# Row sums of a layer norm: from one VectorE reduction to six halving additions on GpSimd, in a graph-attention kernel

## The chip, the cores and the metric

The kernel runs on one core of a Trainium2 chip. The metric is device time of one launch in microseconds (us), lower is better. Three runs of the kernel before took 812.49, 812.71 and 813.79 us; the median is 812.71 us. Engines are called by their short names: PE is TensorE (matmuls), PEld its weight load, DVE is VectorE, ACT is ScalarE, POOL is GpSimd, SP is the engine whose queue issues most DMAs.

## The reference

There are eight independent graphs of N = 1500 nodes with F = 64 features, and one graph-attention layer with four heads of 16 features, followed by a residual and a layer norm over the 64 features of a node:

```python
feats = einsum('bnf,hfo->bhno', h, kernel)
f_self = einsum('bnf,hfd->hbnd', h, attention_kernel)
f_other = einsum('bnf,hfd->hbdn', h, attention_kernel_2)
scores = einsum('hbnd,hbdm->hbnm', f_self, f_other)
masked = a * scores                                  # a is 0 or 1
masked = where(masked >= 0, masked, 0.2 * masked) / sqrt(16)
masked = masked + where(a == 0, -1e9, 0)
attn = softmax(masked, axis=-1) * where(a == 0, 0, 1)
node = relu(einsum('bhnm,bhmo->bhno', attn, feats) + bias)
y = x + concat_heads(node)                           # (8, 1500, 64)
out = (y - mean(y, -1)) / sqrt(var(y, -1) + 1e-5)
```

The change touches only the last line: the two sums over the 64 features of a row, and the first step of the inverse root.

## The kernel before

**Tiling.** The 1500 nodes of a graph are padded to 12 tiles of 128 (`NT`). A graph is called a batch. A batch is worked in three stages (`NS`); a stage holds four tiles of rows, 512 columns of the transposed score matrix (476 in the last stage). A stage has 12 column tiles times 4 heads = 48 units (`SV`), so a batch has 144 units, and the eight batches 1152.

**One unit** goes round three engines. PE makes scores into one of six PSUM banks `z` (L563); DVE clamps them and multiplies by the mask, in place (L886, `relu_mask`); PE adds the score a second time on top (L563 again, called lift); ACT takes the exponential into `probs` (L794). PE multiplies `probs` with the values into `numer` (L600), in half blocks, so that per two units PE does four L563 matmuls and eight L600 matmuls.

**Beside the units.** In the first stage of a batch (stage 0) PE also prepares the next batch in the bank `misc`: transposes of x (L491), projections (L498), values (L504). In stage 1 DVE makes norms of them (L826 to L842), from which a flag says whether the batch is safe for the plain path. The last batch prepares nothing.

**The end of a stage** is finished during the next one. PE transposes the numerators (L538), ACT copies them to `sums`, and DVE and POOL alternate. DVE does `finish`: step 1 and 2 are the denominator and its reciprocal (L893, L897), step 3 sums the 64 features of each row for the mean (L900, `TENSOR_REDUCE`), step 4 does so for the squares (L903). POOL does `y_step` 0 to 3 (divide, bias, relu, residual: L406, L410, L415, L417), and `center` (scale the sum to a mean L425, subtract L429, square L432). All of these work on 128 partitions x 256 elements, four tiles of rows by 64 features; the results of the sums are 128 x 4. Where all three stages of a batch are through, `inverse_root` makes the seed of the inverse root in three DVE steps (L911, L913, L916), and POOL refines it in twelve small steps (`refine`, L443 to L449) and scales the rows (`scale_rows`, L453).

**Who sets the order.** Each engine has a program written out by hand, in order, with semaphores between them. DVE's extra work is placed by unit number within a stage: `FINISH_AT = (None, 16, 18, 34, 44)` puts finish steps 1 to 4 at units 16, 18, 34 and 44, and `ROOT_AT = 62` puts the seed steps behind units 62, 63 and 64 of a batch. POOL's is placed by column tile: masks for the next stage by `MASKS_AT` (L372: turns the adjacency rows into bits), `split` of the projections by `SPLITS_AT`, `y_step` at column tiles 5 and 6, `center` at 9. POOL doesn't follow the units; it runs down its list and stops only at a semaphore. The masks that POOL makes are turned by DMA transposes that SP issues, in the order of SP's own queue, and DVE needs the turned masks at the start of a stage.

The last stage of the last batch is finished behind all loops, by `finish` and `inverse_root` on DVE with POOL between.

Of the kernel before, what the change touches and what calls it, by code (L numbers as in the profile page):

```python
# [5 lines left out]
F32 = mybir.dt.float32  # L6
# [4 lines left out]
ALU = mybir.AluOpType  # L11
# [3 lines left out]
P = 128  # L15
# [4 lines left out]
SJ = 4  # L20
NS = NT // SJ
W = SJ * P
WIDTH = (W, W, N - 2 * W)
HF = H * D
# [15 lines left out]
EPS = 1e-5  # L40
# [15 lines left out]
SEED = 3  # L56
ROOT = 4 * ROOT_STEPS
NEWTON = NS + SEED - 1
# [28 lines left out]
OUT_AT = 12  # L87
NUMER_AT = 5
SUMS_AT = 9
FINISH_AT = (None, 16, 18, 34, 44)  # L90
Y_STEPS = 4
Y_AT = {5: (0, 1), 6: (2, 3)}
ROOT_AT = 62

MASKS_AT = ({0: 0, 1: 1, 2: 2, 3: 3}, {3: 0, 4: 1, 5: 2, 6: 3}, {1: 0, 2: 1, 3: 2, 4: 3})
SPLITS_AT = ({10: (0, 1), 11: (2,)}, {0: (3,), 1: (4,), 2: (5,)}, {})
REFINE_AT = {5: range(0, 4), 6: range(4, 8), 7: range(8, 12)}
SCALE_AT = 7
CENTER_AT = 9
ROOT_EVERY = 1  # L100

_USES = [n for _, n in sorted([(v, n) for n, v in enumerate(PREP_AT)]
                              + [(SV * k + OUT_AT, -1 - k) for k in range(NS)])]
# [5 lines left out]
def gat_layer(nc, x, adj, w_feat, w_self, w_other, bias, out):  # L109
    with ExitStack() as ctx:  # L110
        def sb(name, shape, dt):
            return ctx.enter_context(nc.sbuf_tensor(name, shape, dt))

        def sem(name):
            return ctx.enter_context(nc.semaphore(name))
# [26 lines left out]
        yb = sb("yb", [P, SJ, HF], F32)  # L142
        sq = sb("sq", [P, SJ, HF], F32)
        mean = sb("mean", [P, SJ], F32)
        cent = [sb(f"cent{p}", [P, NT, HF], F32) for p in range(2)]
        var = sb("var", [P, NT], F32)
        rstd = sb("rstd", [P, NT], F32)
        nwt = sb("nwt", [P, NT], F32)
        vs = sb("vs", [P, NT], F32)
# [35 lines left out]
        squared = sem("squared")  # L185
        epi = sem("epi")
        rden_ready = sem("rden_ready")
        y_steps = sem("y_steps")
        mean_ready = sem("mean_ready")
        mean_scaled = sem("mean_scaled")  # L190
        centered = sem("centered")
        newton = sem("newton")
        seeded = sem("seeded")
        refined = sem("refined")
        normed = sem("normed")
# [20 lines left out]
        def at(b, per, n):  # L216
            return b * per + n

        def use(b, n):

            return b * ROUNDS + (PREP_ROUNDS - 1 + n) + (b == 0 and n < OUT_PLACE[0])
# [134 lines left out]
        def _(pool):  # L356
# [43 lines left out]
            def y_step(k, b, st):  # L400
                buf, t0 = (b if st >= 0 else b - 1) % XB, st % NS * SJ
                heads = sums[:, :, 0:D]
                y = yb[:, :, :].rearrange("p j (h d) -> p (j h) d", d=D)
                if k == 0:
                    pool.wait_ge(rden_ready, at(b, NS, st + 1))
                    m = pool.tensor_tensor(heads, heads, rden[:, :].unsqueeze(2).broadcast_to([P, SJ * H, D]), ALU.mult)  # L406
                else:
                    pool.wait_ge(y_steps, at(b, Y_STEPS * NS, Y_STEPS * st + k))
                    if k == 1:
                        m = pool.tensor_tensor(sums[:, :, 0:D].rearrange("p (j h) d -> p j h d", h=H),  # L410
                                               sums[:, :, 0:D].rearrange("p (j h) d -> p j h d", h=H),
                                               bias_rep[:, :].rearrange("p (h d) -> p h d", d=D).unsqueeze(1)
                                               .broadcast_to([P, SJ, H, D]), ALU.add)
                    elif k == 2:
                        m = pool.tensor_scalar(heads, heads, 0.0, None, ALU.max)  # L415
                    else:
                        m = pool.tensor_tensor(y, heads, x_sb[buf][:, t0:t0 + SJ, :]  # L417
                                               .rearrange("p j (h d) -> p (j h) d", d=D), ALU.add)
                m.then_inc(y_steps, 1)

            def center(b, par, st):
                buf = par if st >= 0 else 1 - par
                rows = cent[buf][:, st % NS * SJ:(st % NS + 1) * SJ, :]
                pool.wait_ge(mean_ready, at(b, NS, st + 1))
                pool.tensor_scalar(mean[:, :], mean[:, :], 1.0 / HF, None, ALU.mult).then_inc(mean_scaled, 1)  # L425
                pool.wait_ge(mean_scaled, at(b, NS, st + 1))
                if st == 0:
                    pool.wait_ge(stored[par], (b - par) * 16 + 32)
                pool.tensor_tensor(rows, yb[:, :, :], mean[:, :].unsqueeze(2).broadcast_to([P, SJ, HF]),  # L429
                                   ALU.subtract).then_inc(centered, 1)  # L430
                pool.wait_ge(centered, at(b, NS, st + 1))
                pool.tensor_tensor(sq[:, :, :], rows, rows, ALU.mult).then_inc(squared, 1)  # L432
# [18 lines left out]
            def scale_rows(b, par):  # L451
                pool.wait_ge(refined, at(b, ROOT, ROOT))
                pool.tensor_tensor(cent[par][:, :, :], cent[par][:, :, :],  # L453
                                   rstd[:, :].unsqueeze(2).broadcast_to([P, NT, HF]), ALU.mult).then_inc(normed, 1)

            def batch(b, par, first=False, last=False):
                for st in range(NS):
                    for c in range(NT):
                        if c in MASKS_AT[st] and not (last and st == NS - 1):
                            make_mask(b, st + 1, MASKS_AT[st][c])  # L460
                        if c in SPLITS_AT[st] and not last:
                            for k in SPLITS_AT[st][c]:
                                if k == 0:

                                    for q in range(2):
                                        pool.wait_ge(parts_out[q], at(b, 16, 16))
                                    pool.wait_ge(misc_free, use(b, PREP_PLACE[PROJ_ROUNDS - 1]) + 1)
                                split(k, at(b, SPLITS, SPLITS))
                        if c in REFINE_AT and st == NS - 1 and not first:
                            refine(REFINE_AT[c], b - 1)  # L470
                        if c == SCALE_AT and st == NS - 1 and not first:
                            scale_rows(b - 1, 1 - par)
                        if c in Y_AT and not (first and st == 0):
                            for k in Y_AT[c]:
                                y_step(k, b, st - 1)
                        if c == CENTER_AT and not (first and st == 0):
                            center(b, par, st - 1)

            batches(batch)
            for k in range(Y_STEPS):  # L480
# [327 lines left out]
        def _(dve):  # L808
# [96 lines left out]
            def inverse_root(step, b):  # L905

                dve.wait_ge(newton, at(b, NEWTON, NS + step))
                if step == 0:

                    dve.wait_ge(normed, at(b, 1, 1))  # L910
                    nc.vector.tensor_scalar(vs[:, :], var[:, :], 1.0 / HF, EPS, ALU.mult, ALU.add).then_inc(newton, 1)  # L911
                elif step == 1:
                    nc.vector.tensor_scalar(nwt[:, :].bitcast(I32), vs[:, :].bitcast(I32), 1, None,  # L913
                                            ALU.logical_shift_right).then_inc(newton, 1)
                else:
                    nc.vector.tensor_scalar(rstd[:, :].bitcast(I32), nwt[:, :].bitcast(I32), -1.0, float(0x5F3759DF),  # L916
                                            ALU.mult, ALU.add).then_inc(seeded, 1)
# [15 lines left out]
            def units(b, par, first, last, large):  # L933
                if large:
                    large_scores(b)
                else:
                    dve.sem_inc(big_read, MAXIMA)
                    dve.sem_inc(big_max, MAXIMA + NT)
                    dve.sem_inc(big_parts, PARTS)
                for v in range(VB):  # L940
                    relu_mask(v, b, par, large)
                    if v - PREP_LAG in PREP_AT[VALS_ROUNDS:] and not last:
                        n = PREP_AT.index(v - PREP_LAG)
                        norms(1 - par, n - VALS_ROUNDS, use(b, PREP_PLACE[n]), 3 * (b + 1))
                    k = v // SV
                    if v % SV in FINISH_AT and not (first and k == 0):
                        finish(FINISH_AT.index(v % SV), k - 1, b,
                               use(b, (OUT_PLACE_LAST if last else OUT_PLACE)[k]))
                    if v - ROOT_AT in range(0, ROOT_EVERY * SEED, ROOT_EVERY) and not first:
                        inverse_root((v - ROOT_AT) // ROOT_EVERY, b - 1)  # L950


            starts = []
# [14 lines left out]
                    dve.br(f"dve_next{b}")  # L968

            batches(batch)  # L970
            for step in range(1, len(FINISH_AT)):
                finish(step, -1, B, use(B - 1, NS + 1))
            for step in range(SEED):
                inverse_root(step, B - 1)
# [24 lines left out]
```

## Time and profile before

| | before |
|---|---|
| median of three runs | 812.71 us |
| the profiled execution's own time | 812.01 us |
| its span, first to last instruction | 810.3 us |
| PE busy | 754.6 us, 93% of the span |
| DVE busy | 724.4 us, 89% |
| ACT busy | 669.0 us, 83% |
| POOL busy | 311.9 us, 38% |
| mean granted TensorE clock | 0.981 of full speed |

How to read it: the profiled execution lies 1.7 us above its span and 0.7 us below the median of the three runs. A batch takes about 95 us. Busy time of PE holds pauses too, since the record of a group of matmuls is drawn out where one of them waits; the chain of waits (what released each step) shows them better. A row of a timeline gives start, duration, engine, line, operation, out<-in, count, and in brackets the idle time before it with its releaser. A merged row of n instructions overlaps its neighbours a little, because an engine begins an instruction before the last one's end is recorded; the distance from start to start is what an instruction takes of the engine's time.

### The profile page before, as it was taken

How to read it: one execution, taken by the hardware profiler on the slowest of the kernel's cores; microseconds unless marked ns; L12 is line 12 of the kernel's file. 1: busy time of each engine (PE TensorE's matmuls, PEld its weight loads, DVE VectorE, ACT ScalarE, POOL GpSimd, SP SyncE). 2: the span in 40 equal slices, each digit the busy share in tenths (PEclk: the TensorE clock that was granted, in tenths of full speed). 3: DMA queues.
4: the chain of work that ended last, by engine and by line, in shares of the span. 5: the costliest groups of instructions: out<-in, count | busy, mean ns of one | idle time of the engine just before them, and what ended most of it. 6: DMA issues, size and time to landing. Idle time of an engine off the chain costs nothing.

```text
span 810.3 us, 18757 instructions
## 1 busy us (share of the span) xinstructions
PE 754.6 (93%) x7260; PEld 249.5 (31%) x7260; DVE 724.4 (89%) x1337; ACT 669.0 (83%) x1293; POOL 311.9 (38%) x423
## 2 busy tenths in 40 slices
PE   4199999999999999999999999999999999999991
PEld 3033233332333333332333323333333323323330
DVE  3298999899998999899998999989999899999991
ACT  2289888888888888898888889888888988898891
POOL 3024513344425236154333444352361543442134
PEclk9699999999999999999999999999999999999996
DMA  9898696358992698856984679726878569744000
GB/s 257 183 258 182 207 220 166 123 100 243 244 221 60 163 182 236 201 117 203 164 202 149 118 230 262 211 62 117 224 228 216 91 190 169 213 153 71 4 21 21
DMA packets 195726, 135.39 MB, mean 167 GB/s; under 512 B 177488, under 2 KB 177488, under 8 KB 195632
## 3 DMA queue, kind: packets, MB, share of 16 engines
q1 hardware_dynamic: 192800, 131.65, 66.0%
q10 hardware_dynamic: 2832, 2.49, 1.8%
q8 instruction: 59, 0.97, 0.5%
q14 instruction: 35, 0.29, 0.1%
HBM read 87.79 MB, written 9.36 MB: 120 GB/s over the span
## 4 chain that ended last, share of the span: by engine, by line
PE 74%; DVE 18%; issue 4%; ACT 1%; DMA 1%; POOL 1%; ACTq 1%; POOLq 0%; DVEq 0%
PE z L563 36%; PE numer L600 31%; DVE z L886 15%; PE misc L498 3%; PE misc L538 2%; PE misc L504 1%; DMA w_val<-in_L_gnn_kernel 1%; PE misc L491 1%; ACT probs L794 1%; PE z L498 1%; DVE norm L826 1%; DVE mean L900 0%; ACTq L714 0%; ACT proj L728 0%; POOLq L110 0%
## 5 line engine op out<-in xcount | busy, mean ns | idle before, releaser
L886 DVE SCALAR_TENSOR_TENSOR z<-z,maskT 128x512 f32<-128x512 f32 (+1 forms) x1152 | 694.0, 675 | 50.6 <-PE z L563 49.6
L794 ACT ACTIVATE probs<-z 128x512 f32<-128x512 f32 (+1 forms) x1152 | 622.0, 592 | 107.4 <-PE z L563 88.7
L563 PE MATMUL z<-self_st,other_st 64*128 64x512 f16 (+1 forms) x2304 | 403.5, 379 | 25.4 <-issue 17.4
L600 PE MATMUL numer<-probs,vals 128*32 128x256 f32 (+1 forms) x4608 | 356.7, 385 | 0.6
L563 PEld LDWEIGHTS z<-self_st,other_st 64*128 64x128 f16 x2304 | 112.7, 93 | 339.2 <-ACT probs L794 207.8
L372 POOL TENSOR_SCALAR mask<-edges 128x1500 int16<-128x1500 f32 x96 | 138.4, 1441 | 43.1 <-DMA edges<-in_adj 36.2
L600 PEld LDWEIGHTS numer<-probs,vals 128*32 128x32 f32 x4608 | 93.6, 108 | 155.6 <-ACT probs L794 86.8
L406 POOL TENSOR_TENSOR sums<-sums,rden 128x256 f32<-128x256 f32 x24 | 14.9, 620 | 284.1 <-DVE rden L897 284.1
L425 POOL TENSOR_SCALAR mean<-mean 128x4 f32<-128x4 f32 x24 | 5.4, 226 | 126.9 <-DVE mean L900 126.9
L397 POOL TENSOR_TENSOR part<-proj,part 128x512 f16<-128x512 f32 x21 | 23.8, 1160 | 0.0
L498 PE MATMUL misc<-xT,w_proj 128*128 128x512 f32 (+1 forms) x56 | 23.7, 525 | 0.0
L415 POOL TENSOR_SCALAR sums<-sums 128x256 f32<-128x256 f32 x24 | 20.4, 849 | 1.4
L394 POOL TENSOR_SCALAR part<-proj 128x512 f16<-128x512 f32 x21 | 12.5, 618 | 21.6 <-ACT squares L745 21.6
L417 POOL TENSOR_TENSOR yb<-sums,x_sb 128x256 f32<-128x256 f32 x24 | 17.7, 737 | 2.0
L410 POOL TENSOR_TENSOR sums<-sums,bias_rep 128x256 f32<-128x256 f32 x24 | 17.5, 729 | 1.9
L538 PE MATMUL misc<-ident,o_sb 128*128 128x128 f32 x96 | 15.7, 286 | 0.7 <-ACT o_sb L753 0.7
L429 POOL TENSOR_TENSOR cent<-yb,mean 128x256 f32<-128x256 f32 x24 | 14.7, 612 | 2.0
L432 POOL TENSOR_TENSOR sq<-cent 128x256 f32<-128x256 f32 x24 | 14.7, 612 | 1.9
L753 ACT COPY o_sb<-numer 128x512 f32<-128x512 f32 x24 | 13.9, 580 | 1.2 <-PE numer L600 1.2
L538 PEld LDWEIGHTS misc<-ident,o_sb 128*128 128x128 f32 x96 | 10.1, 141 | 10.6 <-issue 9.5
L504 PE MATMUL misc<-w_val,xT 128*128 128x128 f32 x84 | 13.1, 292 | 0.0
L923 DVE SCALAR_TENSOR_TENSOR part<-z,part 128x512 f16<-128x512 f32 (+1 forms) x4 | 2.1, 556 | 12.2 <-ACT part L728 12.2
(64 smaller groups left out, 197.2 us busy)
## 6 DMA issues: line engine op xcount, KB each, us to landing
edges<-in_adj SPq DMA_DIRECT2D x88, 750.0 KB, 6.3
parts_dram<-part SPq DMA_DIRECT2D x14, 384.0 KB, 4.4
self_st<-parts_dram SPq DMA_DIRECT2D x56, 96.0 KB, 3.3
other_st<-parts_dram SPq DMA_DIRECT2D x56, 96.0 KB, 4.1
edges<-in_adj SPq DMA_DIRECT2D x8, 468.8 KB
x_sb<-in_x SPq DMA_DIRECT2D x8, 352.0 KB
out<-cent SPq DMA_DIRECT2D x8, 352.0 KB
maskT<-mask SPq DMA_TRANSPOSE x96, 4.3
```

Source lines behind the costliest of these rows:

```text
L372: pool.tensor_scalar(mask[j][0:rows, 0:N].bitcast(I16), edges[j][0:rows, :], EDGE_BITS - NO_EDGE_BITS, NO_EDGE_BITS, ALU.mult, ALU.add).th ...
L397: pool.tensor_tensor(parts[1][:, cols], proj[:, cols], parts[0][:, cols], ALU.subtract).then_inc(splits, 1)
L410: m = pool.tensor_tensor(sums[:, :, 0:D].rearrange("p (j h) d -> p j h d", h=H), sums[:, :, 0:D].rearrange("p (j h) d -> p j h d", h=H), b ...
L415: m = pool.tensor_scalar(heads, heads, 0.0, None, ALU.max)
L417: m = pool.tensor_tensor(y, heads, x_sb[buf][:, t0:t0 + SJ, :] .rearrange("p j (h d) -> p (j h) d", d=D), ALU.add)
L498: m = nc.tensor.matmul(dst[:, c:c + n], w_proj[:, t0 % 2, :], xT[:, t0 // 2:t0 // 2 + n // P, :], start=True, stop=True, skip_group_check= ...
L504: m = nc.tensor.matmul(dst[:, (c - 4 * r) * P:(c - 4 * r + 1) * P], xT[:, c, :], w_val[:, :], start=True, stop=True, skip_group_check=True)
L538: m = nc.tensor.transpose(misc[:, j * P:(j + 1) * P], o_sb[:, j * P:(j + 1) * P], ident[:, :])
L563: return nc.tensor.matmul(z[:, v % BUFS, 0:WIDTH[st]], other_st[par][rows, h // RG, c * P:(c + 1) * P], self_st[par][rows, h // RG, st * W ...
L600: m = nc.tensor.matmul(numer[h * OW:(h + 1) * OW, cols], vals[par][:, c, h, :], probs[:, g % PROBS, h, cols], start=c == 0 and half == 0, ...
L794: nc.scalar.activation(slot, bank, ACT.Exp, scale=LOW).then_inc(expd, 1)
L886: nc.vector.scalar_tensor_tensor(bank, bank, FLOOR, maskT[(par + st) % 2][:, c, 0:WIDTH[st]], ALU.max, ALU.mult).then_inc(masked, 1)
```

## The change

Both row sums go from DVE to POOL, for every stage except the last of the last batch, which keeps its DVE reductions. Where DVE had one `TENSOR_REDUCE` over 64 elements, POOL adds the upper half of the row to the lower half six times (64, 32, 16, 8, 4, 2 elements to 1), through a new tile `fold` and a new semaphore `folded`; each addition waits for the one before. `sum_rows` stands behind the y steps (column tile 7), `sum_squares` right behind `center` (column tile 9). The first seed step (`vs` = `var`/64 + eps) moves to POOL as well, into stage 0 behind the sum of squares; the other two seed steps stay on DVE behind units 63 and 64. DVE's finish steps 3 and 4 are gone from the loops.

```diff
-FINISH_AT = (None, 16, 18, 34, 44)
+FINISH_AT = (None, 16, 18)
+FOLDS = 6
+MEAN_AT = 7
-ROOT_EVERY = 1
+        fold = sb("fold", [P, SJ, HF // 2], F32)
+        folded = sem("folded")
...
+            def fold_sum(dst, src, b, which, done):
+                for k in range(FOLDS):
+                    w = HF >> (k + 1)
+                    if k > 0:
+                        pool.wait_ge(folded, at(b, NS, which // 2) * 2 * (FOLDS - 1) + which % 2 * (FOLDS - 1) + k)
+                    a = src if k == 0 else fold
+                    o = dst.unsqueeze(2) if k == FOLDS - 1 else fold[:, :, 0:w]
+                    pool.tensor_tensor(o, a[:, :, 0:w], a[:, :, w:2 * w],
+                                       ALU.add).then_inc(done if k == FOLDS - 1 else folded, 1)
+            def sum_rows(b, st):
+                pool.wait_ge(y_steps, at(b, Y_STEPS * NS, Y_STEPS * (st + 1)))
+                fold_sum(mean[:, :], yb, b, 2 * (st + 1) - 2, mean_ready)
+            def sum_squares(b, st):
+                t0 = st % NS * SJ
+                pool.wait_ge(squared, at(b, NS, st + 1))
+                fold_sum(var[:, t0:t0 + SJ], sq, b, 2 * (st + 1) - 1, newton)
...
+                        if c == MEAN_AT and not (first and st == 0):
+                            sum_rows(b, st - 1)
                         if c == CENTER_AT and not (first and st == 0):
                             center(b, par, st - 1)
+                            sum_squares(b, st - 1)
+                            if st == 0:
+                                pool.wait_ge(newton, at(b - 1, NEWTON, NS))
+                                pool.wait_ge(normed, at(b - 1, 1, 1))
+                                pool.tensor_scalar(vs[:, :], var[:, :], 1.0 / HF, EPS, ALU.mult,
+                                                   ALU.add).then_inc(newton, 1)
...
-                    if v - ROOT_AT in range(0, ROOT_EVERY * SEED, ROOT_EVERY) and not first:
-                        inverse_root((v - ROOT_AT) // ROOT_EVERY, b - 1)
+                    if v - ROOT_AT in range(1, SEED) and not first:
+                        inverse_root(v - ROOT_AT, b - 1)
...
-            for step in range(1, len(FINISH_AT)):
+            for step in range(1, 5):
                 finish(step, -1, B, use(B - 1, NS + 1))
```

DVE's order in stages 1 and 2 of a batch, before (the masks `z<-z,maskT` are the units):

```order
L886 SCALAR_TENSOR_TENSOR z<-z,maskT 128x512 x3
L900 TENSOR_REDUCE mean<-yb 128x4
L886 SCALAR_TENSOR_TENSOR z<-z,maskT 128x512 x5
L828 TENSOR_REDUCE flag_f<-misc 1x8
L832 TENSOR_REDUCE flag_f<-flag_f 1x2
L835 TENSOR_REDUCE flag_f<-flag_f 1x1
L838 TENSOR_SCALAR flag_f<-flag_f 1x1
L842 TENSOR_SCALAR safe<-flag_f 1x1
L886 SCALAR_TENSOR_TENSOR z<-z,maskT 128x512 x5
L903 TENSOR_REDUCE var<-sq 128x4
L886 SCALAR_TENSOR_TENSOR z<-z,maskT 128x512 x3
```

And the same place after the change:

```order
L917 SCALAR_TENSOR_TENSOR z<-z,maskT 128x512 x8
L859 TENSOR_REDUCE flag_f<-misc 1x8
L863 TENSOR_REDUCE flag_f<-flag_f 1x2
L866 TENSOR_REDUCE flag_f<-flag_f 1x1
L869 TENSOR_SCALAR flag_f<-flag_f 1x1
L873 TENSOR_SCALAR safe<-flag_f 1x1
L917 SCALAR_TENSOR_TENSOR z<-z,maskT 128x512 x8
```

The two reductions are gone and the eight units on each side of the flag stand together; the flag's five instructions stay.

POOL's order at the end of a batch's last stage and into the next stage's masks, before:

```order
L453 TENSOR_TENSOR cent<-cent,rstd 128x768
L425 TENSOR_SCALAR mean<-mean 128x4
L429 TENSOR_TENSOR cent<-yb,mean 128x256
L432 TENSOR_TENSOR sq<-cent 128x256
L372 TENSOR_SCALAR mask<-edges 128x1500 x4
```

And one such passage after, between the residual (`yb`) and the four masks (in the list of a last stage, the scaling of the batch before stands ahead of it as it did):

```order
L420 TENSOR_TENSOR yb<-sums,x_sb 128x256
L432 TENSOR_TENSOR fold<-yb 128x128
L432 TENSOR_TENSOR fold<-fold 128x4x16
L432 TENSOR_TENSOR fold<-fold 128x4x8
L432 TENSOR_TENSOR fold<-fold 128x4x4
L432 TENSOR_TENSOR fold<-fold 128x4x2
L432 TENSOR_TENSOR mean<-fold 128x4
L448 TENSOR_SCALAR mean<-mean 128x4
L452 TENSOR_TENSOR cent<-yb,mean 128x256
L455 TENSOR_TENSOR sq<-cent 128x256
L432 TENSOR_TENSOR fold<-sq 128x128
```

Behind the last row of this piece stand the other five additions of the squares, and then the four masks: twelve more instructions ahead of the masks, and no wait for DVE among them.

## Rows read from the trace of the kernel before

**Rows 1.** The page's busy time: us, share of the span, instructions.
```profile
PE 754.6 (93%) x7260; PEld 249.5 (31%) x7260; DVE 724.4 (89%) x1337; ACT 669.0 (83%) x1293; POOL 311.9 (38%) x423
```

**Rows 2.** Waits: engine and line, waited for: us, times, longest.
```profile
DVE z L886 <- PE z L563: 49.6, 89, 13.3
POOL mean L425 <- DVE mean L900: 126.9, 24, 8.3
```

**Rows 3.** Timeline of DVE, stage 0 of the last batch.
```profile
723.06 0.41 DVE L900 TENSOR_REDUCE mean<-yb 128x4 f32<-128x256 f32 x1
723.38 6.07 DVE L886 SCALAR_TENSOR_TENSOR z<-z,maskT 128x512 f32<-128x512 f32 x10
729.36 0.41 DVE L903 TENSOR_REDUCE var<-sq 128x4 f32<-128x256 f32 x1
729.69 9.06 DVE L886 SCALAR_TENSOR_TENSOR z<-z,maskT 128x512 f32<-128x512 f32 x15
```

**Rows 4.** Chain that ended last (start, us, what), the same stage.
```profile
722.96 0.63 PE z L563 x4
...
724.16 0.95 PE z L563 x4
...
730.46 0.95 PE z L563 x4
```

**Rows 5.** Timeline of DVE, stage 0 of a batch that prepares the next.
```profile
248.44 1.90 DVE L886 SCALAR_TENSOR_TENSOR z<-z,maskT 128x512 f32<-128x512 f32 x3 [0.78 <-PE z L563]
250.24 0.41 DVE L900 TENSOR_REDUCE mean<-yb 128x4 f32<-128x256 f32 x1
...
251.71 2.49 DVE L886 SCALAR_TENSOR_TENSOR z<-z,maskT 128x512 f32<-128x512 f32 x4 [0.45 <-PE z L563]
...
258.48 0.41 DVE L903 TENSOR_REDUCE var<-sq 128x4 f32<-128x256 f32 x1
258.80 9.06 DVE L886 SCALAR_TENSOR_TENSOR z<-z,maskT 128x512 f32<-128x512 f32 x15
```

**Rows 6.** Chain, the same stage.
```profile
251.35 0.54 PE z L563 x4
...
259.73 0.81 PE z L563 x4
```

**Rows 7.** Chain, stages 1 and 2 of the same batch.
```profile
283.26 0.32 DVE mean L900
...
319.86 0.94 PE z L563 x4
```

**Rows 8.** Timeline of DVE, a first seed step and the unit behind it.
```profile
175.11 0.16 DVE L911 TENSOR_SCALAR vs<-var 128x12 f32<-128x12 f32 x1
...
175.18 0.69 DVE L886 SCALAR_TENSOR_TENSOR z<-z,maskT 128x512 f32<-128x512 f32 x1
```

**Rows 9.** Groups by line on POOL: busy us, mean ns of one, idle before.
```profile
L429 POOL TENSOR_TENSOR cent<-yb,mean 128x256 f32<-128x256 f32 x24 | 14.7, 612 | 2.0
...
L453 POOL TENSOR_TENSOR cent<-cent,rstd 128x768 f32<-128x768 f32 x8 | 11.8, 1472 | 0.6
```

**Rows 10.** Timeline of POOL, two refining steps chained by a semaphore.
```profile
196.38 0.21 POOL L443 TENSOR_TENSOR nwt<-rstd 128x12 f32<-128x12 f32 x1
196.67 0.21 POOL L445 TENSOR_TENSOR nwt<-nwt,vs 128x12 f32<-128x12 f32 x1
```

**Rows 11.** Timeline of POOL, a batch's last stage: scaling, mean, masks.
```profile
214.28 1.47 POOL L453 TENSOR_TENSOR cent<-cent,rstd 128x768 f32<-128x768 f32 x1
218.34 0.23 POOL L425 TENSOR_SCALAR mean<-mean 128x4 f32<-128x4 f32 x1 [2.58 <-DVE mean L900]
...
220.03 6.01 POOL L372 TENSOR_SCALAR mask<-edges 128x1500 int16<-128x1500 f32 x4
```

**Rows 12.** Timeline of SP's queue: the transposes of these masks.
```profile
227.38 6.50 SPq L256 DMA_TRANSPOSE maskT<-mask  x3
```

**Rows 13.** Windows: PE, PEld, DVE, ACT, POOL busy, granted clock, DMA share, GB/s.
```profile
713.65:717.23 3.58, 3.58 (x38) 1.01 (x36) 3.58 (x7) 3.19 (x6) 2.93 (x4) 1.00 1.07 378
718.42:722.00 3.58, 3.58 (x39) 1.09 (x36) 3.58 (x7) 3.25 (x7) 0.00 (x0) 1.00 0.11 31
```

## The prediction

> **What bounds the kernel now.** The page comes first: PE is busy 93% and DVE 89% of the span [rows 1], so PE looks like the bound, with DVE close behind. That share is not enough to judge an edit on DVE, since PE's records are drawn out while it waits. So I asked two sharper questions. Who waits for whom: DVE waits for PE 49.6 us in all, of which 13.3 are one wait at the start [rows 2], so about 36 us over eight batches. For the rest DVE runs without a gap. And the timeline against the chain, stage by stage.
>
> In stage 0 of the last batch DVE is saturated: ten units in a row, a reduction, fifteen units in a row, with no idle mark [rows 3]. A unit takes 0.60 us there: the first of the ten starts at 723.38 and the reduction behind them at 729.36, which is 5.98 us for ten. The chain for the same stretch runs over PE, and this is what a reader must see: its four L563 matmuls take 0.63 us as a rule, but 0.95 us right behind the mean's reduction and again right behind the variance's [rows 4]. Where PE is not held up they take 0.54 (the first of [rows 6]). So PE there waits 0.09 us every two units for DVE's pace, and 0.32 us more for each reduction. The chain names PE, and DVE's reductions pass through it at full price.
>
> In stage 0 of a batch that prepares the next, PE has more work (projections, values) and DVE waits for it: 0.78 us ahead of the three units before the mean's reduction, and 0.45 us just behind it [rows 5]. PE shows no pause behind that reduction, 0.54 [rows 6]. So that one is covered. The variance's reduction comes ten units later, when the preparing is over; fifteen units follow it without a gap [rows 5], and PE's next step is stretched from 0.54 to 0.81 [rows 6]. In stages 1 and 2 the chain passes over the mean's reduction itself, 0.32 us, or shows PE stretched to 0.94 behind the variance's [rows 7].
>
> **What is removed from DVE.** There are 24 finishes of a stage, one of them behind the loops and unchanged. So 23 x 2 = 46 reductions leave DVE, and 7 first seed steps. A reduction takes 0.41 us by its record, but 723.38 - 723.06 = 0.32 and 729.69 - 729.36 = 0.33 us from start to start [rows 3]; I take 0.33. A seed step takes 175.18 - 175.11 = 0.07 us from start to start [rows 8]. Together 46 x 0.33 + 7 x 0.07 = 15.7 us of DVE's time.
>
> What of it lies on the path: the mean's reduction in stage 0 is covered in batches 1 to 6 (counted from 0; batch 0 has none in stage 0, batch 7 prepares nothing and is the stage of [rows 3]). That takes 6 away. The other 40 are followed by saturated DVE: 40 x 0.33 = 13.2 us. The seed steps stand at the beginning of the long gapless run of stage 1, 7 x 0.07 = 0.5 us. Sum 13.7 us.
>
> Does PE let DVE have it? PE needs 0.54 and 0.57 us for its two parts of two units, 1.11 us, where DVE needs 2 x 0.60 = 1.20. Where a reduction goes, the pause of 0.32 behind it goes too, and PE still waits 0.09 every two units: DVE stays the bound in these stretches, and what is late next is the same mask, 0.33 earlier. In stage 2 units are narrower, but PE's stretched step behind the reduction (0.94) shows that it waits there as well [rows 7]. From below, an edit that frees DVE gives 0 where PE is in front; from above it gives 0.33, and I take 0.33 by the pauses. A reduction could give more than its own time only if PE caught up a later wait of its own, and none is seen.
>
> **What is added to POOL.** The trace has no addition of 128, 64, ... 4 elements there, so the price is bounded by rows. 128 x 256 elements take 612 ns and 128 x 768 take 1472 [rows 9]: (1472 - 612)/512 = 1.68 ns an element of a partition, and 182 ns for none. 12 elements take 0.21 us, and start to start of two chained by a semaphore is 0.29, so 0.08 lies between [rows 10]. The six additions write 128, 64, 32, 16, 8 and 4 elements, 252 in all: 252 x 1.68 = 0.42 us, plus 6 x 0.19 = 1.14, plus 6 x 0.08 = 0.48, which gives 2.05 us a sum. At most, each would take the 0.61 of 256 elements, 6 x 0.69 = 4.1 us; at least, the 0.21 of the small ones, 6 x 0.29 = 1.7. I take 2.05, since the small ones are near the 12 elements of a row. Over 46 sums that is 94 us elapsed and 46 x 1.56 = 72 us busy, so POOL's 312 becomes about 384 us, 47%.
>
> It is hidden as long as nobody waits for what POOL makes. A mean used to be waited for 126.9 us in 24 times, up to 8.3 each [rows 2], because DVE stood in its own list at unit 34; that wait is gone, and the sums start as soon as the residual is written. In stages 0 and 1 POOL is therefore through with a stage earlier than before, by the 5 to 8 us of that wait less 4.1 us for two sums. The tightest place is stage 2, where scaling of the batch before comes first. It ends at 214.28 + 1.47 = 215.75; before, the mean was there at 218.34, and the masks went from 220.03 to 226.04 [rows 11]. Now: 215.75, sum 2.05, scale and subtract and square 220.03 - 218.34 = 1.69, sum 2.05, masks from about 221.6 to 227.6. That is 1.6 us later. They are turned by SP from 227.38 on, three of them issued over 6.5 us [rows 12]: the first mask (about 223) has 4 us to spare, and the fourth (227.6) is not asked for before about 233. Even at 4.1 us a sum the first would be ready at 227.2 and the fourth at 231.7. What is queued behind the sums on POOL is nothing but these masks, and no one else waits. The seed's first step stands now behind the squares of stage 0, some 20 us ahead of unit 63, where DVE asks for it.
>
> A rule speaks against the edit. The Trainium skill (GPSIMD Engine Reference, "Engine selection") sends a reduction along the free dimension to VectorE's `tensor_reduce`, and calls elementwise work with two inputs about twice as slow on GpSimd. By the rows it is far worse here: 2.05 us against 0.33 for one sum, six times. If all of it lay in the path, 46 x (2.05 - 0.33) = 79 us would be added; the sum above holds because the place, not the engine's speed, decides.
>
> **Sum.** 812.01 - 13.7 = 798.3 us against the profiled execution's own time; the median of the runs is 0.7 us above that execution, so the forecast for the median is 799.0 us, 1.7% faster. The tail behind the loops is unchanged.
>
> **Rivals.**
> 1. *Part of it is caught by another wait.* In stage 1 DVE also has the norm and the flag, at which PE is held, and PE has its own norms rounds; if PE or these waits set stage 1, the 8 x 2 reductions and the seeds there give nothing: 16 x 0.33 + 0.5 = 5.8 us less, 804.8. For it: these extras do stand around both reductions. Against: the mean's reduction itself is a link of the chain there [rows 7].
> 2. *Nothing is gained.* PE at 93% busy is the bound and DVE's relief becomes idle time: 812.7. For it, [rows 1] and the stage 0 of [rows 5]. Against, the 0.95 us steps of [rows 4].
> 3. *Slower: POOL's accesses hold up the masks on DVE.* The sums are two-input work of POOL beside DVE, 72 us more of it. If a microsecond of it cost DVE a quarter, 18 us would be added where 13.7 are gained: 817. It decides from 13.7/72 = 19% on. Against it: DVE makes seven units in 3.58 us both while POOL is busy 2.93 us with y steps and while it is idle [rows 13]. The additions have narrower shapes, which no row shows. The Trainium skill (GPSIMD Engine Reference, "Key points") says that GpSimd shares its SBUF interfaces with VectorE, with contention for VectorE instructions that have two SBUF inputs or run in a two-port mode; the units' mask has one input in PSUM, so by the rule it is spared, and the trace agrees with 3.58 us in both windows.
>
> **Chances and range.** Forecast 0.75, with its own range 797.5 to 801. Rival 1, in whole or part (801 to 805): 0.15. Rival 2: 0.04. Rival 3: 0.04. More gain than forecast, through waits of PE at the stage borders: 0.02. The range 797.0 to 804.0 leaves out rivals 2 and 3 and the end of rival 1. What can be told from no change is about 0.2%, 1.6 us. Faster 0.92, same 0.03, slower 0.05.
>
> **What would show it.** DVE: 46 reductions fewer, busy time down by about 46 x 0.41 + 7 x 0.16 = 20 us; the units still at 0.60 us; ten units later no gap. The chain: no steps of 0.95 us in stage 0 of the last batch; the wait of 0.45 us in [rows 5] grown to about 0.78, as the mean's reduction was covered there. POOL: each sum about 2.05 us, no wait for DVE at the mean, masks of stage 2 about 1.6 us later but no wait for DMA at DVE's first unit of a stage. PE's clock as before. The forecast is wrong if units on DVE take longer than 0.60 us while POOL adds, if DVE shows new idle time for PE in stages 1 and 2, or if a stage's first unit waits for its masks.

## The result and the profile after

The changed kernel takes 799.65 us (median of four runs, 799.17 to 800.08); the kernel before takes 812.65 us on the same terms (812.49 to 813.79). The ratio is 0.9837, with a 95% interval of 0.9824 to 0.985: 13 us less, 1.6%. The forecast was 799.0 with a range of 797.0 to 804.0. The profiled execution took 799.72 us with a span of 797.9. The granted TensorE clock within the loops was 1.00 before and after (its upper level, 2.4 GHz); over the first 20 us, ahead of them, it was 0.74 after and 1.00 before, and the whole run's mean 0.974 and 0.981.

The page's busy times of the changed kernel, in the form of [rows 1]:

```profile
PE 740.6 (93%) x7260; PEld 247.5 (31%) x7260; DVE 709.0 (89%) x1284; ACT 666.0 (83%) x1293; POOL 390.0 (49%) x706
```

DVE has 53 instructions less (46 reductions, 7 seed steps) and POOL 283 more (46 x 6 additions and 7 seeds). The shares of PE and DVE are still 93% and 89%: both totals fell with the span. A share of busy time alone would not have shown what was won.

The timeline of DVE in stage 0 of the last batch, in the place of [rows 3]:

```profile
703.10 24.58 DVE L917 SCALAR_TENSOR_TENSOR z<-z,maskT 128x512 f32<-128x512 f32 x41
727.84 1.30 DVE L917 SCALAR_TENSOR_TENSOR z<-z,maskT 128x512 f32<-128x512 f32 x2 [0.16 <-PE z L594]
```

41 units in one run, 24.58 us. With the last unit's overlap of 0.1 us taken off that is 0.60 us each, as before. The chain there, in the place of [rows 4]:

```profile
713.74 0.63 PE z L594 x4
...
719.72 0.63 PE z L594 x4
```

From 705 to 724 us every one of PE's steps of four matmuls takes 0.63 us (one 0.62); no 0.95 is left. PE still waits 0.09 us every two units for DVE.

In a batch that prepares the next, the timeline of DVE in the place of [rows 5]:

```profile
246.31 2.49 DVE L917 SCALAR_TENSOR_TENSOR z<-z,maskT 128x512 f32<-128x512 f32 x4 [0.78 <-PE z L594]
249.58 2.49 DVE L917 SCALAR_TENSOR_TENSOR z<-z,maskT 128x512 f32<-128x512 f32 x4 [0.78 <-PE z L594]
```

The second wait was 0.45 us behind the mean's reduction and is 0.78 now. The reduction's 0.33 us has become idle time.

The stages can be laid side by side by the copy of the numerators on ACT, which stands once in each stage. In a middle batch the three distances were 33.57, 31.55 and 29.92 to 29.96 us before, and are 33.25, 30.83 and 29.27 to 29.43 after. The middle one spans stage 1: it gained 0.72 us, which is two reductions and a seed step at full price (2 x 0.33 + 0.07 = 0.73). From the first of the 24 copies to the last it is 717.01 us before (75.64 to 792.65) and 703.68 after (76.53 to 780.21): 13.3 us less, against 13.7 forecast. The loops of the profiled execution begin 0.9 us later after the change, because the DMA of the weights landed later (15.99 us against 14.64), which the change doesn't touch. The last copy stands 12.4 us earlier, and so does the span's end.

The sums on POOL, two groups by line (busy us, mean ns of one, idle before):

```profile
L432 POOL TENSOR_TENSOR fold<-yb 128x128 f32<-128x128 f32 x23 | 10.5, 455 | 1.3
L432 POOL TENSOR_TENSOR mean<-fold 128x4 f32<-128x4 f32 x23 | 4.7, 203 | 1.8
```

The timeline of POOL in a batch's last stage, in the place of [rows 11]:

```profile
212.83 1.47 POOL L476 TENSOR_TENSOR cent<-cent,rstd 128x768 f32<-128x768 f32 x1
214.26 0.45 POOL L432 TENSOR_TENSOR fold<-yb 128x128 f32<-128x128 f32 x1
...
216.40 0.23 POOL L448 TENSOR_SCALAR mean<-mean 128x4 f32<-128x4 f32 x1
...
220.22 6.01 POOL L375 TENSOR_SCALAR mask<-edges 128x1500 int16<-128x1500 f32 x4
```

A sum takes 216.40 - 214.26 = 2.14 us, 2.05 was estimated. The row of the mean's scaling carries no wait for DVE any more. The masks start 7.39 us behind the start of the scaling of rows, where it was 5.75, so 1.64 us later, as worked out.

### The profile page after: what moved, and what is told of

Read it like the earlier page. It is cut to its first block, busy times and chain, and to the rows that moved or that the text cites. A ratio compares the mean times of both kernels' runs of the same rounds, so it can differ in the third digit from the quotient of the medians.

```text
span 797.9 us, 18987 instructions
## 1 busy us (share of the span) xinstructions
PE 740.6 (93%) x7260; PEld 247.5 (31%) x7260; DVE 709.0 (89%) x1284; ACT 666.0 (83%) x1293; POOL 390.0 (49%) x706
## 4 chain that ended last, share of the span: by engine, by line
PE 74%; DVE 18%; issue 3%; ACT 1%; DMA 1%; POOL 1%; ACTq 1%; POOLq 0%; DVEq 0%
PE z L594 35%; PE numer L631 32%; DVE z L917 16%; PE misc L529 3%; PE misc L569 2%; PE misc L535 2%; DMA w_val<-in_L_gnn_kernel 1%; PE misc L522 1%; ACT probs L825 1%; PE z L529 1%; DVE norm L857 1%; ACTq L745 0%; ACT proj L759 0%; POOLq L111 0%; DVE flag_f L869 0%
## 5 line engine op out<-in xcount | busy, mean ns | idle before, releaser
L917 DVE SCALAR_TENSOR_TENSOR z<-z,maskT 128x512 f32<-128x512 f32 (+1 forms) x1152 | 689.5, 674 | 52.3 <-PE z L594 51.3
L594 PE MATMUL z<-self_st,other_st 64*128 64x512 f16 (+1 forms) x2304 | 390.2, 379 | 25.0 <-issue 17.2
L409 POOL TENSOR_TENSOR sums<-sums,rden 128x256 f32<-128x256 f32 x24 | 14.9, 622 | 267.8 <-DVE rden L928 267.8
L432 POOL TENSOR_TENSOR fold<-fold 128x64 f32<-128x64 f32 (+3 forms) x184 | 46.0, 250 | 14.4
L420 POOL TENSOR_TENSOR yb<-sums,x_sb 128x256 f32<-128x256 f32 x24 | 17.7, 738 | 2.0
L569 PE MATMUL misc<-ident,o_sb 128*128 128x128 f32 x96 | 15.7, 286 | 0.7 <-ACT o_sb L784 0.7
L529 PE MATMUL z<-xT,w_proj 128*128 128x512 f32 (+1 forms) x8 | 4.2, 694 | 9.9 <-DMA w_val<-in_L_gnn_kernel 9.9
```

The source lines that it names most:

```text
L432: pool.tensor_tensor(o, a[:, :, 0:w], a[:, :, w:2 * w], ALU.add).then_inc(done if k == FOLDS - 1 else folded, 1)
L529: m = nc.tensor.matmul(dst[:, c:c + n], w_proj[:, t0 % 2, :], xT[:, t0 // 2:t0 // 2 + n // P, :], start=True, stop=True, skip_group_check= ...
L569: m = nc.tensor.transpose(misc[:, j * P:(j + 1) * P], o_sb[:, j * P:(j + 1) * P], ident[:, :])
L594: return nc.tensor.matmul(z[:, v % BUFS, 0:WIDTH[st]], other_st[par][rows, h // RG, c * P:(c + 1) * P], self_st[par][rows, h // RG, st * W ...
L917: nc.vector.scalar_tensor_tensor(bank, bank, FLOOR, maskT[(par + st) % 2][:, c, 0:WIDTH[st]], ALU.max, ALU.mult).then_inc(masked, 1)
```

## The experiments

My theory was: DVE's time counts only where DVE is saturated, POOL's time counts nowhere. The rivals were that stage 1 gives nothing, and that POOL's work holds up DVE. Each run below has its own runs of the kernel before on the same chip; the ratios are to those. Their medians are 812.38, 812.47 and 812.80 us, so times of different runs compare to within half a microsecond.

**All means back on DVE.**

```diff
+def mean_on_dve(b, st):
+    return True
...
-                        if c == MEAN_AT and not (first and st == 0):
+                        if c == MEAN_AT and not (first and st == 0) and not mean_on_dve(b, st):
                             sum_rows(b, st - 1)
...
+                    if v % SV == 34 and not (first and k == 0) and mean_on_dve(b, k):
+                        finish(3, k - 1, b, 0)
```

> The changed kernel, but the sum for the mean is a DVE reduction again in all 23 looped finishes (behind unit 34 of a stage); the squares and the first seed step stay on POOL. My theory (a reduction costs its 0.33 us wherever DVE is saturated, and nothing in stage 0 of the six batches 1 to 6, where PE's preparing is the bound): 17 x 0.33 = 5.6 us slower than the changed kernel, 805.2 us, and 7.4 us faster than the kernel before. Rival A (every reduction costs its time): 23 x 0.33 = 7.6, 807.2 us. Rival B (the gain came from POOL not waiting, not from DVE's time): the wait of POOL for the mean is back, so nearly the whole gain goes, about 812.

Measured 805.11 us, ratio 0.9906 (0.9891 to 0.9921). The theory's 805.2 holds; 807.2 (each reduction at full price) and 812 (the gain came from POOL's wait) don't. The wait of POOL for DVE's mean was back at 126.7 us in this run, as long as before the change, and only 5.5 us of the gain went with it.

**Six of them back, in two places.** The same edit with the condition `1 <= b <= 6 and st == 0`:

> The changed kernel, but six mean reductions are back on DVE, those in stage 0 of batches 1 to 6. My theory (covered by PE's preparing): 799.65 us as the changed kernel, within 0.3; DVE's wait for PE behind unit 34 falls from 0.78 to 0.45 us. Rival A (DVE's time counts everywhere): 6 x 0.33 = 2.0 us slower, 801.6 us.

and with `1 <= b <= 6 and st == 1`:

> The changed kernel, but six mean reductions are back on DVE, those in stage 1 of batches 1 to 6, so the same number as in the kernel with them in stage 0. My theory (DVE is saturated there): 6 x 0.33 = 2.0 us slower than the changed kernel, 801.6 us, in the trace 0.33 us more for each of six stages. Rival 1 of the prediction (stage 1 is set by the norm, the flag and PE's norms rounds, and gives nothing): 799.65 us.

Both ran on the same chip, one after the other. With the six in stage 0: 799.31 us (798.84 to 799.71), ratio 0.9838. With the six in stage 1: 801.34 us (800.54 to 801.8), ratio 0.9860. The same six instructions cost nothing in one place and 2.0 us in the other, 0.34 us each. Timeline of DVE, the kernel with the six in stage 0:

```profile
245.53 1.90 DVE L924 SCALAR_TENSOR_TENSOR z<-z,maskT 128x512 f32<-128x512 f32 x3 [0.78 <-PE z L601]
247.33 0.41 DVE L938 TENSOR_REDUCE mean<-yb 128x4 f32<-128x256 f32 x1
...
248.80 2.49 DVE L924 SCALAR_TENSOR_TENSOR z<-z,maskT 128x512 f32<-128x512 f32 x4 [0.45 <-PE z L601]
```

The wait behind the reduction is 0.45 us again. With the six in stage 1, the timeline of DVE has no wait around it, and each of the six stages took 31.15 to 31.24 us from copy to copy instead of 30.83 to 30.84 in the changed kernel:

```profile
279.31 1.88 DVE L924 SCALAR_TENSOR_TENSOR z<-z,maskT 128x512 f32<-128x512 f32 x3
281.11 0.41 DVE L938 TENSOR_REDUCE mean<-yb 128x4 f32<-128x256 f32 x1
281.43 3.08 DVE L924 SCALAR_TENSOR_TENSOR z<-z,maskT 128x512 f32<-128x512 f32 x5
```

Rival 1, that stage 1 gives nothing, falls with it.

**Less and more work on POOL.** One addition for each sum instead of six:

```diff
-                for k in range(FOLDS):
...
+                pool.tensor_tensor(dst.unsqueeze(2), src[:, :, 0:1], src[:, :, 1:2], ALU.add).then_inc(done, 1)
```

> The changed kernel with only one 128 x 4 addition for each sum on POOL instead of six chained ones; five sixths of each sum are left out, so mean and variance are not the reference's. POOL is busy about 60 us less. My theory (POOL is off the path and costs DVE nothing): 799.65 us, within 0.3, units on DVE still 0.60 us. Rival 3 (POOL's additions hold up DVE): faster; at a tenth of POOL's time it would be 6 us, 793.7.

and each sum twice in one chain (`REPEAT = 2`):

```diff
+                per = REPEAT * FOLDS - 1
+                for n in range(REPEAT * FOLDS):
+                    k, end = n % FOLDS, n == REPEAT * FOLDS - 1
...
+                    a = src if k == 0 else fold
+                    o = dst.unsqueeze(2) if end else fold[:, :, 0:w]
```

> The changed kernel with every sum on POOL made twice over in one chain of twelve additions (the second pass gives the result). POOL: 2.14 us a sum become 4.3, about 78 us more busy in all. My theory (hidden; nobody waits for POOL): 799.65 us, within 0.3. Rival 3 (POOL's two-input work holds up DVE): slower in proportion, 8 us at a tenth: 807.

Measured 799.31 us (798.51 to 800.2; ratio 0.9840, 0.9827 to 0.9854) and 799.67 us (799.13 to 799.99; ratio 0.9836, 0.9823 to 0.9850). POOL was busy 323.0 us in the one, 464.7 us in the other, 142 us apart, and the times are the same within their intervals. Rival 3, in the form of a price on each microsecond of POOL, falls.

**Each sum four times** (`REPEAT = 4`).

> The changed kernel with every sum made four times over, a chain of 24 additions, 8.6 us a sum; POOL's list then takes about 90 of the 93.4 us of a batch. My theory, walked through the lists: y steps of stage 0 start about 4 us late, masks of stage 1 are made about 14 us later than now and still turned before unit 48, so nobody on the path waits: 799.65 to 801 us. Rival C (the cover of POOL's list ends before that, DVE's first units of a stage wait for their masks or PE for the stacks): 803 us and more, with waits of DVE or PE for DMA at the beginning of stages. Rival 3 (POOL holds up DVE): 23 us more at a tenth, 823.

Measured 820.78 us, ratio 1.0096 (1.0081 to 1.0112): 21 us slower than the changed kernel, where I had given 1.4 at most. The theory failed, but no rival had the reason. Rival 3 names a time close by (823), but its price on every microsecond of POOL had given nothing in the two runs above. The waits show nothing: DVE waited for PE 51.4 us in all, against 51.3 in the changed kernel, and for no DMA, so no mask was late. The timeline of DVE does:

```profile
237.92 1.33 DVE L927 TENSOR_SCALAR den<-sums 128x16 f32<-128x16 f32 x1
239.16 1.28 DVE L920 SCALAR_TENSOR_TENSOR z<-z,maskT 128x512 f32<-128x512 f32 x2
```

with the timeline of POOL:

```profile
234.74 6.01 POOL L376 TENSOR_SCALAR mask<-edges 128x1500 int16<-128x1500 f32 x4
```

The denominator's maximum, 128 x 16 elements, took 1.33 us in place of 0.16, and it ended at 239.25, just where POOL's third mask of four ended (234.74 plus three quarters of 6.01 is 239.25). POOL's list had become so late that its masks ran while DVE did its small tensor_scalars. Over the run, the 24 maxima were longer by 10.1 us together and the first seed steps by 4.9 us, 15.0 of the 16.4 us that the loops had lost. The rest of the 21 us is mostly the tail, 22.1 us behind the last copy where it was 17.7: POOL comes to it late. How late POOL's list had become stands in its waits, first in the changed kernel, then in this one:

```profile
POOL sums L409 <- DVE rden L928: 267.8, 24, 17.2
POOL sums L410 <- DVE rden L931: 31.7, 17, 9.4
```

In the changed kernel POOL waits in all 24 stages for DVE's reciprocal, so it stands idle while DVE does the maximum ahead of it, and each of the 24 maxima takes its usual 0.16 to 0.18 us. With fourfold sums that wait is nearly gone, and 14 of the 24 were held by a mask.

**The same, with the maximum as a reduction.** To see whether the kind of the DVE instruction matters:

```diff
-                    nc.vector.tensor_scalar(den[:, :], sums[:, :, D], 1e-30, None, ALU.max).then_inc(epi, 1)
+                    nc.vector.reduce_max(den[:, :], sums[:, :, D:D + 2], axis=AX_X).then_inc(epi, 1)
```

> The kernel with every sum made four times over, where only one DVE instruction is of another kind: the denominator's maximum is a reduction over two columns (the second holds 1e-30) instead of a tensor_scalar with the same result. In the trace of the kernel with fourfold sums the tensor_scalars of DVE that met a mask of POOL lasted until that mask's end (up to 1.33 us instead of 0.16), 10.1 us in all for the denominators and 4.9 us for the seed steps. Theory: DVE's tensor_scalar from SBUF to SBUF is held while POOL makes a mask, and a reduction isn't, as the units' masks aren't; the denominators' 10 us come back: 820.8 - 10 = 810.8 us, the seed steps still held. Rival: every small DVE instruction that meets a mask on POOL is held, or the time is lost to late masks: no change, 820.8.

Measured 816.05 us (814.48 to 816.88), ratio 1.0042 (1.0028 to 1.0056). It came back by 4.7 us, not 10. The groups by line of DVE:

```profile
L949 DVE TENSOR_SCALAR nwt<-vs 128x12 int32<-128x12 int32 x8 | 6.0, 750 | 0.0
L952 DVE TENSOR_SCALAR rstd<-nwt 128x12 int32<-128x12 int32 x8 | 5.7, 709 | 0.0
...
L929 DVE TENSOR_REDUCE den<-sums 128x16 f32<-128x32 f32 x24 | 4.2, 174 | 4.0 <-ACT sums L792 4.0
```

The reduction was never held (174 ns, and none above 0.19 us), though 19 of the 24 began while a mask ran; nor was the reciprocal behind it (240 ns), 8 of which began beside a mask. But the stages moved against POOL's list, and both seed steps, tensor_scalars too, met masks now: 6.0 + 5.7 us where they take 1.3 each, 9.1 us held in all. Before it was 15.0, so 5.9 less held, and 4.7 us less time. The mechanism is confirmed in its kind; my number wasn't, since I had taken the seed steps as they were. The loops are still 11.9 us longer than the changed kernel's, of which 9.1 are held time; the other 2.8 aren't accounted for.

**A probe.** What on POOL holds such an instruction?

```diff
+                    if not large and not first and not last and v >= 2 * SV + 19:
+                        dve.wait_ge(probed, probes[0])
+                        nc.vector.tensor_scalar(probe[1][:, :], probe[0][:, :], 1e-30, None, ALU.max).then_inc(probed, 1)
```

> A probe, one look: the changed kernel with a small DVE tensor_scalar (128 x 16, SBUF to SBUF, on tiles of its own) behind each unit from 19 on in stage 2 of batches 1 to 6, 174 in all, while POOL goes through its refining, scaling, sums and masks. Theory that any work of POOL holds it: long ones beside the sums too. Theory that only POOL's masks do (tensor_scalar of 128 x 1500): 0.16 us beside the sums and the multiplications of POOL, and up to 1.4 us beside masks. If none is held beside sums, the kernel takes at least 174 x 0.08 = 14 us longer.

One run, 850.27 us. Timeline of DVE in the probe kernel:

```profile
209.79 0.28 DVE L987 TENSOR_SCALAR probe<-probe 128x16 f32<-128x16 f32 x1
...
212.47 1.47 DVE L987 TENSOR_SCALAR probe<-probe 128x16 f32<-128x16 f32 x1
...
214.41 0.16 DVE L987 TENSOR_SCALAR probe<-probe 128x16 f32<-128x16 f32 x1
...
221.80 1.05 DVE L987 TENSOR_SCALAR probe<-probe 128x16 f32<-128x16 f32 x1
```

and of POOL:

```profile
209.65 0.85 POOL L420 TENSOR_SCALAR sums<-sums 128x256 f32<-128x256 f32 x1
...
212.43 1.47 POOL L478 TENSOR_TENSOR cent<-cent,rstd 128x768 f32<-128x768 f32 x1
...
214.39 1.26 POOL L434 TENSOR_TENSOR fold<-fold 128x64 f32<-128x64 f32 x4
...
219.86 6.00 POOL L377 TENSOR_SCALAR mask<-edges 128x1500 int16<-128x1500 f32 x4
```

A probe that starts 0.04 us into the scaling of 128 x 768 lasts to its end, 1.47 us. One beside a mask lasts to that mask's end. One beside the relu (209.65) takes 0.28 and is through 0.43 us ahead of the relu's end. One beside the additions of a sum takes its 0.16. Counted over all 174: of 24 that began while a mask ran, all 24 were held (0.62 to 1.18 us); beside the scaling, 6 of 7 (up to 1.47); beside the first two y steps, 12 of 12, to the step's end (0.27 and 0.33 us); beside the relu, 6 of 6, but for 0.28 us only; beside the sums' additions, none of 36; with POOL idle, none of 47. The other 42 took 0.16 us beside the residual, centering, squaring and refining; they began at most 0.13 us ahead of the end of POOL's instruction or just ahead of its start, so they tell nothing.

So the second theory, masks alone, is wrong too: the scaling and the first y steps hold a probe as well. The additions are not cleared by this run, though none of 36 was held. Of these, 6 began 0.02 us into an addition of 128 x 64, 11 began 0.03 us ahead of the end of one, and the rest began in a gap between two. A probe that began 0.03 us into the scaling wasn't held either, while those at 0.04 were. So whether such an addition holds a tensor_scalar that begins in its middle is not shown.

**Two more edits of the same kind, meant to be faster.** The flag's five instructions spread between units:

```diff
+                    if v - PREP_LAG - PREP_AT[-1] in (1, 2, 3) and not last:
+                        norm_flags(v - PREP_LAG - PREP_AT[-1], 1 - par, use(b, PREP_PLACE[PREP_ROUNDS - 1]), 3 * (b + 1))
```

> A version meant to be faster than both: the changed kernel, where the five small DVE instructions of the safe flag, which now stand in one chained row (0.82 us from the first to the next unit), are spread behind units 87 (one), 88 (two), 89 and 90 (one each). My theory (a small DVE instruction costs 0.08 us behind a unit, as the seed steps do, and the rest of the 0.82 is waiting of each for the one before): 7 x (0.82 - 5 x 0.08) = 2.9 us faster than the changed kernel, 796.7 us. Rival (PE's norms round and its own backlog set the pace there): 799.65 us.

Measured 797.34 us (796.14 to 797.56), ratio 0.9806 (0.9793 to 0.9820). The loops took 700.92 us from first to last copy, 2.8 less than the changed kernel's. In the timeline of DVE a flag instruction now costs 0.07 to 0.12 us from its start to that of what follows, 0.09 in this one:

```profile
282.17 0.16 DVE L859 TENSOR_REDUCE flag_f<-misc 1x8 f32<-1x24 f32 x1
282.26 0.68 DVE L925 SCALAR_TENSOR_TENSOR z<-z,maskT 128x512 f32<-128x512 f32 x1
```

And the denominator's maximum and reciprocal moved to POOL:

```diff
-FINISH_AT = (None, 16, 18)
+FINISH_AT = (None,)
...
+                    pool.wait_ge(misc_free, misc_n + 1)
+                    pool.tensor_scalar(den[:, :], sums[:, :, D], 1e-30, None, ALU.max).then_inc(epi, 1)
+                    pool.wait_ge(epi, at(b, NS, st + 1))
+                    pool.tensor_tensor(rden[:, :], den[:, :], minus[:, :], ALU.pow).then_inc(rden_ready, 1)
```

> A version meant to be faster than both: the changed kernel, where also the last two finish steps leave DVE. POOL makes the denominator's maximum and its power of -1 (two operations of 128 x 16) ahead of the y steps. DVE loses 0.08 us (maximum) and 0.16 us (reciprocal), start to start, in each of 23 stages. My theory (DVE is saturated or holds up PE at units 16 to 20 in every stage, in stage 0 too, as PE's steps are stretched there to 0.65 and 0.77): 23 x 0.24 = 5.5 us faster than the changed kernel, 794.2 us. Rival A (in stage 0 of six batches PE's preparing covers them): 17 x 0.24 = 4.1, 795.6 us. Rival C (the power is slow on POOL and its list comes late): 800 us and more.

Measured 796.79 us (796.47 to 797.56), ratio 0.9803 (0.9790 to 0.9816): 2.9 us gained where 5.5 were expected. In the loops all of it was there, 698.16 us from first to last copy against 703.68, 5.5 less. What was lost stands in the tail, where nothing covers POOL. Its timeline:

```profile
776.29 0.26 POOL L411 TENSOR_SCALAR den<-sums 128x16 f32<-128x16 f32 x1 [7.82 <-ACT sums L797]
776.63 2.93 POOL L413 TENSOR_TENSOR rden<-den,minus 128x16 f32<-128x16 f32 x1
```

The power of 16 elements takes 2.93 us. DVE's reciprocal takes 0.25.

**All together,** with DVE's reciprocal kept in the tail (`y_step(k, B, -1, None)` and no power there):

> The best version: the changed kernel with the flag's instructions spread between units, and the denominator's maximum and power on POOL in the loops, while the tail behind the loops keeps DVE's reciprocal. Within the loops the version with the power on POOL gained 5.5 us over the changed kernel (first to last copy of a numerator: 703.7 against 698.2 us), and lost 2.9 of it in the tail, where POOL's power takes 2.93 us; the spread flag gained 2.8 us in the loops. Theory: the two add, 799.65 - 5.5 - 2.8 = 791.4 us. Rival (one pause hides the other, as PE's norms round stands between them): 793 to 794.

Measured 792.10 us (791.09 to 792.36), ratio 0.9747 (0.9734 to 0.9760). It beats both kernels: 20 us under the kernel before and 7.5 under the changed one. The two edits nearly add: the loops took 696.04 us, 7.6 less than the changed kernel's, where 5.5 + 2.8 = 8.3 were expected. What took the other 0.7 is open.

## Why the prediction was right

By its own steps:

- *PE's 93% is not the bound; DVE's reductions pass through PE's chain at full price where DVE is saturated.* Right. The 0.95 us steps are gone, and six reductions put back in stage 1 cost 0.34 us each.
- *The mean's reduction in stage 0 of six batches is covered.* Right, 0.45 us of wait became 0.78, and six put back there cost nothing.
- *46 x 0.33 + 7 x 0.07 = 15.7 us of DVE's time, 13.7 on the path.* DVE's busy time fell from 724.4 to 709.0, by 15.4; the loops by 13.3. Of the difference of 0.4, 0.26 us stands at the end of stage 2 in two batches, which gained 0.49 and 0.57 us instead of 0.66. In the first of them most of it is a pause of PE between the last units of the stage and the first of the next, 0.63 us long instead of 0.51, for which the profile names no wait; its cause is open. The last part of the prediction named 20 us for the fall of DVE's busy time, which was wrong: a reduction's record of 0.41 overlaps the next unit's by 0.08, and busy time counts the overlap once.
- *A sum on POOL 2.05 us, POOL busy 384 us.* 2.14 us and 390.0. The first addition was the one mis-sized most: 455 ns, where 128 x 1.68 + 190 = 405 were worked out. Hidden all the same.
- *Masks of stage 2 1.6 us later, and nobody waits.* Right, 1.64.
- *Rival 3, POOL holds up DVE.* For the units' masks it was rightly put low: their time doesn't depend on POOL's load. But the prediction looked at the units alone and not at DVE's small tensor_scalars, and in the step "even at 4.1 us a sum" it looked only at who waits for masks. At 8.6 us a sum the price came by another way. That the changed kernel pays nothing on this way is slack that the prediction didn't work out: 267.8 us of POOL's waiting for DVE's reciprocal keep its large instructions away from the maxima.

On that way the Trainium skill bears. The trace first: a DVE tensor_scalar of 128 x 16 from SBUF to SBUF lasted up to 1.47 us beside POOL, a reduction 0.17, a unit with its input in PSUM 0.60 from start to start, as with POOL idle. VectorE: DVE Perf Modes, "Mode 2×_2P", says that a tensor_scalar between SBUF tensors may use both read ports, in fp32 as well, and that a PSUM operand excludes it; GPSIMD Engine Reference, "Key points", names instructions in a two-port mode, beside those with two SBUF inputs, as the ones that contend with GpSimd. By that rule the tensor_scalars are exposed and the units aren't. The trace agrees for the units, and for the tensor_scalars of 128 x 12 and 128 x 16, which a mask held to its end (239.25 both). It doesn't agree for all: POOL's power of 128 x 16 didn't hold them, and the flag's two tensor_scalars of one element weren't held by masks (both in the last section). That the two-port mode is the reason is not shown, since no row tells the mode.

## What to carry to other kernels

Price an edit at each place where it stands: the same reduction was worth 0.34 us in one stage and nothing in another, and the pause of the engine that the chain names, 0.95 against 0.63 us, tells which. Moving work to an engine that is six times slower at it pays as long as that engine's list has room. Here the room ended before anyone waited for its results, when its masks drifted onto DVE's small tensor_scalars; what POOL itself still waits for tells how far that is, 267.8 us in the changed kernel and 31.7 where it had ended. Keep the tail out of it: there nothing covers the slower engine, and 2.8 of 5.5 us were given back in one piece.

## What the runs showed of the hardware that I had not expected

A DVE tensor_scalar of 128 x 16 elements from SBUF to SBUF, 0.16 us by itself, was held until POOL's running instruction ended: 24 of 24 beside masks of 128 x 1500, up to 1.47 us beside a scaling of 128 x 768, 12 of 12 beside two y steps of 128 x 256. Beside POOL's relu of 128 x 256 it took 0.28 us and, by POOL's record, ended ahead of it, and POOL's power of 128 x 16 didn't hold one at all. For the last, the timeline of DVE in the kernel with the power on POOL:

```profile
266.71 0.17 DVE L952 TENSOR_SCALAR nwt<-vs 128x12 int32<-128x12 int32 x1
```

and of POOL:

```profile
265.32 2.93 POOL L413 TENSOR_TENSOR rden<-den,minus 128x16 f32<-128x16 f32 x1
```

The seed step ran inside the power's 2.93 us and took its usual 0.17, and so in each of the seven batches where the two met. And that power itself is dear: 2.93 us for 16 elements a partition, where a multiplication of 12 takes 0.21.

Nor is every DVE tensor_scalar from SBUF to SBUF held beside a mask. The flag's two, of one element, met masks in seven batches of the changed kernel and took 0.20 us each time, as in the one batch without a mask beside them. In the timeline of DVE:

```profile
564.31 0.20 DVE L869 TENSOR_SCALAR flag_f<-flag_f 1x1 f32<-1x1 f32 x1
564.55 0.20 DVE L873 TENSOR_SCALAR safe<-flag_f 1x1 int32<-1x1 f32 x1
```

and POOL's mask around it:

```profile
564.25 1.44 POOL L375 TENSOR_SCALAR mask<-edges 128x1500 int16<-128x1500 f32 x1 [0.36 <-DMA edges<-in_adj]
```
